# Four graph layers on eight cores: the queue of the two early weight transfers

### What is the reference?

```python
h = jnp.maximum(_layernorm(x, axis=-1), 0.0)
x = x + _L0_gnn_ref(h, adj, a, qw, qb, kw, kb, vw, vb, pw, pb)   # typed edge attention
h = jnp.maximum(_layernorm(x, axis=-1), 0.0)
x = x + _L1_gnn_ref(h, adj, W, B)                                # mean over in-neighbours
h = jnp.maximum(_layernorm(x, axis=-1), 0.0)
x = x + _L2_gnn_ref(h, adj, W, a)                                # masked additive attention
h = jnp.maximum(_layernorm(x, axis=-1), 0.0)
x = x + _L3_gnn_ref(h, adj, A)                                   # typed dot attention

# layer 0, where the change acts
src, dst, val = x @ qw.T + qb, x @ kw.T + kb, x @ vw.T + vb
scores = jnp.einsum('bnd,det,bme->bnmt', src, a, dst)
s = take_along_axis(scores, clip(edges, 0)[..., None], axis=-1)[..., 0]
out = softmax(leaky_relu(s, 0.2), axis=-1) @ val @ pw.T + pb
```

### What was edited?

The two transfers of the early weights leave SyncE's program, where they stood between the halves of x and the later weights, and stand at the head of ScalarE's program.

```diff
@@ SyncE
                     if all_types:
                         sp.dma_start(a_sb[:, :, :], a_rest).then_inc(w_fold_in, 16)
                     else:
-                        sp.dma_start(w_early[:, 0:FOLDED * D], early[:, 0:FOLDED * D]).then_inc(w_fold_in, 16)
-                        sp.dma_start(w_early[:, FOLDED * D:], early[:, FOLDED * D:]).then_inc(w_rest_in, 16)
                         sp.dma_start(w_later[:, :, :], later).then_inc(w_later_in, 16)
@@ ScalarE
                 with when(act):
+                    if not all_types:
+                        act.dma_start(w_early[:, 0:FOLDED * D], early[:, 0:FOLDED * D]).then_inc(w_fold_in, 16)
+                        act.dma_start(w_early[:, FOLDED * D:], early[:, FOLDED * D:]).then_inc(w_rest_in, 16)
                     for ev in order:
                         if ev[0] == "split":
```

### What does the profiler show before the change?

One profiled execution on the slowest core, in us unless ns is written; L12 is line 12 of the kernel. 1 busy time (PEld: TensorE's weight loads), 2 busy tenths in 40 slices (PEclk: granted clock), 3 DMA queues, 4 the chain that ended last, 5 costly groups with the idle time before them and its releaser, 6 DMA issues.

```text
span 166.2 us, 3480 instructions; the slowest of 8 cores (163.4 to 166.2 us)
## 1 busy us (share of the span) xinstructions
PE 137.3 (83%) x1255; PEld 111.2 (67%) x1255; DVE 127.7 (77%) x354; ACT 104.1 (63%) x198; POOL 88.1 (53%) x79
## 2 busy tenths in 40 slices
PE   6279899899979899799669349999999889997930
PEld 6255456477647688699558239999994467776830
DVE  1755788998898996699969974798997688889610
ACT  3235478883767676512084699697577898879500
POOL 1594581999997022992637978500349075650000
PEclk9965999999999999999999985899999999999996
DMA  5759990000000000000000000000000000002110
GB/s 129 163 106 120 154 160 11 0 0 4 2 0 0 4 0 4 4 4 0 0 0 4 0 0 0 0 4 0 4 0 4 0 0 0 4 0 63 34 34 8
DMA packets 3747, 4.25 MB, mean 26 GB/s; under 512 B 272, under 2 KB 2448, under 8 KB 3728
## 3 DMA queue, kind: packets, MB, share of 16 engines
q0 software_dynamic: 1152, 2.10, 8.6%
q1 hardware_dynamic: 2576, 1.90, 4.6%
HBM read 5.57 MB, written 0.52 MB: 37 GB/s over the span
## 4 chain that ended last, share of the span: by engine, by line
PE 57%; DVE 17%; ACT 8%; issue 7%; DMA 3%; POOL 2%; SPq 0%; ACTq 0%; DVEq 0%; POOLq 0%
PE turned L737 10%; PE out_ps L756 8%; PE scores L425 7%; PE scores L427 6%; PE scores L426 6%; DMA xs<-in_x 3%; PE out_ps L425 2%; PE scores L666 2%; PE out_ps L427 2%; PE out_ps L426 2%; DVE seen_words L1190 2%; PE scores L668 2%; DVE scores L1093 2%; POOL rstd L473 2%; DVE pT L1166 2%
## 5 line engine op out<-in xcount | busy, mean ns | idle before, releaser
L737 PE MATMUL turned<-ident,probs 128*128 128x128 f32 x192 | 26.6, 284 | 7.1 <-ACT probs L893 6.0
L511 POOL TENSOR_SCALAR minus<-code 128x1024 bf16<-128x1024 f16 x8 | 29.2, 3656 | 0.7
L893 ACT ACTIVATE probs<-z,exp_bias 128x1024 f32<-128x1024 f32 x24 | 27.6, 1151 | 2.6 <-DVE exp_bias L930 2.5
L737 PEld LDWEIGHTS turned<-ident,probs 128*128 128x128 f32 x192 | 22.5, 147 | 9.9 <-ACT probs L893 9.1
L473 POOL TENSOR_TENSOR rstd<-var_eps,minus_half 128x2 f32<-128x2 f32 (+1 forms) x11 | 10.3, 937 | 28.4 <-DVE minus_mean L985 28.4
L1166 DVE TENSOR_TENSOR pT<-turned,pT 128x512 f16<-128x512 f32 x32 | 20.5, 683 | 4.2 <-ACT pT L909 4.1
L909 ACT ACTIVATE pT<-turned 128x512 f16<-128x512 f32 x32 | 17.4, 598 | 5.0 <-PE turned L737 5.0
L425 PE MATMUL out_ps<-val_hi,pT 128*128 128x128 f16 x112 | 19.5, 219 | 0.5 <-DVE xs L1180 0.5
L427 PE MATMUL out_ps<-val_hi,pT 128*128 128x128 f16 x112 | 19.5, 219 | 0.0
L426 PE MATMUL out_ps<-val_lo,pT 128*128 128x128 f16 x112 | 19.5, 219 | 0.0
L536 POOL TENSOR_TENSOR z<-s_j,minus 128x1024 f32<-128x1024 f32 (+1 forms) x8 | 16.3, 2053 | 5.1 <-issue 3.2
(11 more groups left out here) (240 smaller groups left out, 356.1 us busy)
## 6 DMA issues: line engine op xcount, KB each, us to landing
code<-in_adj POOLq DMA_DIRECT2D x8, 256.0 KB, 9.6
xs<-in_x SPq DMA_DIRECT2D x2, 256.0 KB, 4.2
w_later<-in_later SPq DMA_DIRECT2D x1, 384.0 KB, 8.2
w_early<-in_early SPq DMA_DIRECT2D x1, 256.0 KB, 6.4
out_x<-xs SPq DMA_DIRECT2D x1, 256.0 KB, 2.3
w_early<-in_early SPq DMA_DIRECT2D x1, 195.5 KB, 7.5
out_x<-xs SPq DMA_DIRECT2D x1, 128.0 KB, 3.5
out_x<-xs SPq DMA_DIRECT2D x2, 64.0 KB, 1.6
```

What stands on the lines that cost most here:

```text
L511: nc.gpsimd.tensor_scalar(minus[:, r, :], code[:, r, :], 0.0, MASKED, ALU.is_equal, ALU.mult).then_inc(minus_done, 1)
L737: mm = nc.tensor.transpose(turned[:, hf, j * P:(j + 1) * P], probs[:, g % 2, c * P:(c + 1) * P], ident[:, :])
L893: nc.scalar.activation(probs[:, g % 2, :], z[:, g % Z, :], ACT.Exp, bias=exp_bias[:, g % 2:g % 2 + 1], accum_out=row_sum[:, g % 4:g % 4 + ...
```

### How long did it take before?

| what | value |
|---|---|
| time, median of 3 runs | 168.04 us (167.79 to 168.15) |
| the profiled execution's own time | 168.3 us |
| its span on the slowest core (core 7) | 166.2 us |
| spans of the eight cores | 163.4 to 166.2 us |
| mean granted TensorE clock by core | 0.949 (cores 1 and 7) to 0.973 (core 0) |
| busy on core 7: PE, DVE, ACT, POOL | 137.3, 127.7, 104.1, 88.1 us |

### Did it help?

Change in run time: +2.1%.

The kernel with the change took 171.36 us (median of 4 runs, 170.82 to 171.59) beside 167.91 us for the kernel before (167.31 to 168.15): a ratio of 1.0211, with a 95% interval from 1.0176 to 1.0245. It is slower by some 3.45 us. The profiled execution took 171.59 us, with spans of 165.9 to 169.8 us on the eight cores; core 7 is the slowest again.

The account below looks back on a forecast made before the run. The prediction took the head to be bound by the second half of x on core 7, the slowest, and by the first weights on core 0. Sum: 168.04 + 0.5, about 168.5 us, range 167.3 to 169.6.

Parts of the forecast that it names:

- A core bound by the weights: Program head: a core, such as core 0, whose wait is the first weight transfer, 6.42 us from an issue at 1.77 us.
- the 0.7 us: Program head: the most a core waiting for weights could win, about 0.7 us, before the chain of x takes over.
- the stated bound: Program head: the second half of x lands up to 1.3 us later, with 256 KB and 195.5 KB moving at 343 GB/s.
- the term of the sum: Program head: the 0.5 us delay of x, an estimate, standing in full on core 7's chain and added to 168.04 us.
- the halving for partial overlap: Program head: the delay of x's second half taken as 0.5 us instead of up to 1.3 us, since transfers partly overlap.
- If x lands no later, 167.5 us: Program head, strongest opposing case: weight-bound cores gain 0.7 us, the slowest part of that; faster by over 0.2% had chance 0.32.

### Why was the prediction wrong in size?

The main cause of the 3.45 us: the early weights were taken out of the place behind x and put beside it, and x, which everything on the chain waits for, landed late. In the mean of the cores the statistics of its first half started at 6.25 us instead of 4.21 us, those of its second half at 8.66 us instead of 5.84 us, and the first predicated copy of layer 0 at 20.66 instead of 17.47 us. It is shown from both sides. With the weights issued first in SyncE's one queue, without ScalarE, x was as late (8.77 us) and the kernel took 170.89 us. With the weights in ScalarE's queue but held until 2.26 us, x was on time (5.71 us) and the kernel took 168.82 us. The late landing of x, and with it most of the loss, is thus one of order, not of the queue. The Trainium skill, page "DMA: Bandwidth & Descriptors", section "Issuing engines are not separate DMA queues", says that transfers run on the same 16 DMA engines and interleave whichever engine issued them; the trace agrees, with 95 packets of weights and 130 of x in the microsecond from 3 to 4 us on core 7.

Point by point:

- *The issues come ahead of ScalarE's table load, some 1.0 us earlier.* Right: 0.73 us instead of 1.77 us. The load moved to 1.77 us and held up nothing.
- *A core bound by the weights can win at most 0.7 us; core 7 wins nothing.* Right for core 7; the 0.7 us was not put to the test, as nothing was won: the fold of the weights started 2.73 us earlier in the mean (5.46 instead of 8.19 us), but the transposes behind it waited for x.
- *The weights share the engines with x, and x lands late, in full on the chain; slower.* Right in mechanism and direction. From the first copy to the end the kernel took 147.0 us before and 146.7 us after, so nothing later hid the delay.
- *By the rate of 343 GB/s the second half of x is late by at most 1.3 us, with partial overlap 0.5 us.* This is the step that failed. The delay of its statistics was 2.82 us in the mean, twice the stated bound and more than five times the term of the sum. Three errors lie in it. First, the rate: 343 GB/s was the burst of x alone, in one slice of 0.75 us of core 7's DMA view. The next three slices showed 161, 27 and 126 GB/s, when the weights should have followed. Before the change, core 7 moved 0.33 MB from 3 to 4 us, all of it x, in packets of 32 ns on average (130.6% of 16 us, over 652 packets), and 0.07 MB from 4 to 5 us, with the bulk of x through, in packets of 222 ns (86.1%, over 62 packets):

```profile
q1 hardware_dynamic: 62, 0.07, 86.1%
```

  With the change the two queues together moved 1.07 MB on core 7 from 2 to 7 us, 214 GB/s. At that rate the 0.46 MB of weights take 2.2 us and not 1.3 us, an estimate that reaches most of the 2.82 us. Second, the halving for partial overlap: there was no such relief. In the microsecond from 3 to 4 us x got 0.07 MB instead of 0.33 MB on core 7, and on every core less than before. Third, the sum left the first half of x where it was. It came 2.04 us later in the mean, and on core 7 its statistics started at 8.49 us instead of 4.06 us, and those of the second half followed right behind them (9.96 us).
- *If x lands no later, 167.5 us.* The condition did not hold with the change. Where it did hold, with ScalarE's issues held to 2.26 us, the weights were late instead and the kernel took 168.82 us.

Another estimate, found only afterwards, lies in the landings of the kernel before, read by place in the queue: on its core 7 the first transfer was in near 4.0 us, the second near 6.4 us, the third near 8.2 us and the fourth near 9.8 us. With 0.46 MB of weights beside x, the second half of x would land near the third or the fourth place, 1.8 to 3.4 us later. That the measured 2.82 us lies in this range is partly luck, as the third and the fourth place had the slow microsecond from 4 to 5 us ahead of them, which the changed kernel does not show.

With x stored in runs of 2 KB, so that its packets are as long as those of the weights, the change still cost 2.37 us (170.26 against 167.89 us): by the medians the short packets of x are at most a third of the loss, and no part of it is shown to be theirs. With only the first 256 KB of weights on ScalarE the second half of x was late by 1.85 us in the mean and the kernel took 170.43 us (169.71 to 171.13). That fits a loss that grows with the bytes put beside x, but the executions overlap with those of the whole change (170.82 to 171.59 us), so it is not shown.

What stays open is why the DMA engines slowed down from 4 to 5 us in the kernel before, with the bulk of x through (0.04 to 0.07 MB on the eight cores). It is not a stretch that every transfer behind the first half megabyte meets: with the weights first in SyncE's queue, core 7 moved 0.25 MB in the same microsecond, and no core less than 0.14 MB in any from 2 to 7 us. Open is also what makes up the rest of the delay beyond the 2.2 us; no run separated memory from the engines.

### What carries over to other kernels?

Issuing a transfer from an idle engine does not give it engines of its own: it takes them from what is moving, and if that heads the critical chain, the chain pays. Keep the first-needed transfer alone at the head, as the kernel before did, and price a change of order by what the engines moved over the whole stretch or by the landing times of the places in the old queue, not by bytes over the best rate. The wait that a moved transfer ends is worth something only if the next instruction behind it does not wait for the transfer that it displaced.

### What did the runs show of the hardware?

- ScalarE's DMA issues are not held by its table load: with the load running from 0.72 to 2.00 us they went out at 0.87 and 1.29 us, ahead of the activation that stands before them in the program (2.02 us). Only a wait on that activation's semaphore held them, to 2.26 us.
- Two queues at work shared the DMA engines by no fixed ratio of packets. From 3 to 4 us, with 512 B packets of x beside weights in packets of up to 2 KB, the counts ran from 130 to 95 (core 7) to 444 to 66 (core 0), and over the eight cores each queue moved 1.12 MB. With 2 KB packets of x they were nearly even on every core (99 to 92 on core 6, moving 0.17 and 0.16 MB). The Trainium skill, page "DMA: Bandwidth & Descriptors", section "Queues, rings and completion order", says that each engine takes turns between its queues packet by packet, a packet there being typically 9 to 17 descriptors; the even counts agree with it, and the uneven ones do not show turns of one profile packet each.
- The landing time of a transfer depended on its place: 256 KB of weights took 2.6 to 3.5 us from issue to landing over the eight cores when first in the queue, 5.7 to 7.0 us behind x, and 6.6 to 8.2 us on a queue of their own, issued at 2.26 us, behind x and beside the later weights.
